# A fused graph, attention and expert kernel: the output bias moved to GpSimd, the softmax sums formed by products with ones

### What is the reference?

```python
# x: [128 batches, 128 tokens, 128], adj: [128, 128, 128], float32
x = x + gnn(layernorm(x), adj)
x = x + ffn(layernorm(x))

def gnn(x, adjacency):
    agg = epsilon * x + einsum('bnm,bmd->bnd', adjacency, x)
    h = silu(rmsnorm(agg @ W1 + b1, rms_weight))      # 512 wide
    return h @ W2 + b2                                # b2 is the bias of the second layer

def ffn(x):
    h = rmsnorm(x, ln1_w)
    q, k, v = rope(h @ wq.T), rope(h @ wk.T), h @ wv.T   # 4 heads of 32, 2 for k and v
    att = softmax(where(causal, q @ k.T / sqrt(32), -1e30))
    x = x + (att @ v) @ wo.T
    flat = rmsnorm(x, ln2_w)
    # router over 8 experts, the two best; gates normalised by their sum
    return x + sum_e gate_e * ((silu(flat @ w1[e].T) * (flat @ w3[e].T)) @ w2[e].T)
```

### What was edited?

GpSimd adds the bias `b2g` to the residual rows in place, one 128x512 operation for each group, before VectorE adds the graph output to them. The bias terms, their preparation on VectorE and the two bfloat16 products of each group are gone. In GpSimd's order the step `rstd_2` now stands ahead of the last of the eight scatters of a group. The exponentials no longer accumulate; TensorE multiplies the transposed probabilities by a 128x32 block of ones, once for each head, which gives the sums already transposed and repeated over the 32 rows of the head, and VectorE's reciprocal reads them from PSUM and writes `rsumT`.

```diff
+            def add_b2(a):
+                pool.wait_ge(S("ln1_done"), a + 1)
+                x1 = x1_of(a).rearrange("p (b d) -> p b d", b=PER_GROUP)
+                pool.tensor_tensor(x1, x1, b2g.unsqueeze(1).to_broadcast([128, PER_GROUP, DIM]), ALU.add
+                                   ).then_inc(S("b2_added"), 1)
...
-            pipelined(pool, [("D", tokens_step), ("D", sums_out), ("Z", rstd_1), ("A", rrms_1),
-                             ("B", ratio_2), ("Z", add_epsilon), ("B", ln_logits_out), ("D", scatter), ("A", rstd_2),
+            pipelined(pool, [("D", tokens_step), ("D", sums_out), ("A", add_b2), ("Z", rstd_1), ("A", rrms_1),
+                             ("B", ratio_2), ("Z", add_epsilon), ("B", ln_logits_out), ("D", scatter_most), ("A", rstd_2), ("D", scatter_last),
                              ("C", rrms_2)],
...
-                    act.wait_ge(S("rsum_done"), c)
                     for n in range(PER_GROUP):
                         last = act.activation(probs[:, h, n * 128:(n + 1) * 128], pb[1 + h][:, n * 128:(n + 1) * 128],
-                                              ACT.Exp, bias=neg_max[:, h, n:n + 1],
-                                              accum_out=prob_sums[:, n, h:h + 1])
+                                              ACT.Exp, bias=neg_max[:, h, n:n + 1])
...
-            def rsum_widen(c):
-                act.wait_ge(S("rsum_done"), c + 1)
-                act.wait_ge(S("rsumT_psum"), c)
-                act.copy(rsum_wide[:], rsum[:].unsqueeze(3).to_broadcast([128, PER_GROUP, HEADS, HEAD_DIM])
-                         ).then_inc(S("rsum_wide_done"), 1)
...
-            def rsumT_out(c):
-                act.wait_ge(S("rsumT_psum"), c + 1)
-                act.wait_ge(S("yT_done"), c)
-                act.copy(rsumT[:], pa[0][:]).then_inc(S("rsumT_done"), 1)
...
                 dve.wait_ge(S("gnn_psum"), 2 * a + half + 1)
+                dve.wait_ge(S("b2_added"), a + 1)
                 dve.tensor_tensor(x1, pa[half][:, 0:COLS // 2], x1, ALU.add).then_inc(S("x1_done"), 1)
...
             def sums_inverse(c):
-
-                dve.wait_ge(S("probs_done"), 4 * c + 4)
-                dve.wait_ge(S("rsum_wide_done"), c)
-                dve.reciprocal(rsum[:], prob_sums[:]).then_inc(S("rsum_done"), 1)
+                dve.wait_ge(S("sums_psum"), c + 1)
+                dve.reciprocal(rsumT[:], pa[0][:]).then_inc(S("rsumT_done"), 1)
...
-            middle = [("D", ranked), ("D", gates), ("D", slots), ("A", ms_out), ("C", yT_out), ("B", ropes_k),
+            middle = [("D", ranked), ("D", gates), ("D", slots), ("A", ms_out), ("C", sums_inverse), ("C", yT_out), ("B", ropes_k),
...
-            head = [("B", norm_2), ("C", probsT_out_0), ("C", sums_inverse), ("C", probsT_out_1), ("A", gram_product)]
+            head = [("B", norm_2), ("C", probsT_out_0), ("C", probsT_out_1), ("A", gram_product)]
...
             def gnn_out(a):
-                for half in range(2):
-                    pe.wait_ge(S("scaled_done"), 4 * a + 3 + half)
-                    pe.matmul(pa[half][:, 0:COLS // 2], sum_terms[:], b2_terms[:].rearrange("p r d -> p (r d)"),
-                              start=True, stop=False)
...
-                                         start=False, stop=(n % 2 == 1 and c == GNN_CHUNKS - 1))
+                                         start=(c == 0), stop=(c == GNN_CHUNKS - 1))
...
-            def rsum_turn(c, a):
+            def prob_sums(c, a):
                 if a is not None:
 
                     pe.wait_ge(S("gram_product_done"), a + 1)
-                pe.wait_ge(S("rsum_wide_done"), c + 1)
-                for n in range(PER_GROUP):
-                    last = pe.transpose(pa[0][:, cols(n)], rsum_wide[:, n, :, :].rearrange("p h d -> p (h d)"),
-                                        ident[:])
-                last.then_inc(S("rsumT_psum"), 1)
+                for h in range(HEADS):
+                    last = pe.matmul(pa[0][32 * h:32 * h + 32, :], ones[:, 0:HEAD_DIM], probsT[:, h, :], start=True, stop=True)
+                last.then_inc(S("sums_psum"), 1)
```

More of the change, by code:

```diff
@@ L100, in gnn_attention_moe @@
         b1g_sq = sb("b1g_sq", [128, GNN_CHUNKS])
[L101 to L104, removed]
         gram = sb("gram", [128, DIM])
@@ L160, in gnn_attention_moe @@
         probsT = sb("probsT", [128, HEADS, COLS])
-        prob_sums = sb("prob_sums", [128, PER_GROUP, HEADS])
-        rsum = sb("rsum", [128, PER_GROUP, HEADS])
-        rsum_wide = sb("rsum_wide", [128, PER_GROUP, HEADS, HEAD_DIM])
         rsumT = sb("rsumT", [128, COLS])
@@ L487, in rrms_2, with scatter_most, scatter_last @@
                                    ).then_inc(S("exponents_done"), 1)
-            def scatter(d):
+            def scatter_most(d):
                 scatter_first(d)
-                scatter_second(d)
+                scatter_choice(d, 1, range(PER_GROUP - 1))
+            def scatter_last(d):
+                scatter_choice(d, 1, range(PER_GROUP - 1, PER_GROUP))
             def scatter_first(d):
@@ L501, in scatter_second, with scatter_choice @@
                 scatter_choice(d, 1)
-            def scatter_choice(d, k):
-                for n in range(PER_GROUP):
+            def scatter_choice(d, k, batches=range(PER_GROUP)):
+                for n in batches:
                     pool.indirect_dma_start(t["sorted"][:],
@@ L524, in _ @@
                        ("C", sums_out), ("C", rrms_2), ("C", tokens_step), ("D", last_second)],
-                      first_steps=[("A", rrms_1), ("Z", rstd_1), ("Z", add_epsilon), ("A", rstd_2)],
+                      first_steps=[("A", rrms_1), ("Z", rstd_1), ("A", add_b2), ("Z", add_epsilon), ("A", rstd_2)],
                       once={0: gnn_weights})
@@ L674, in numerators @@
                 act.activation(numer8[:], exponents[:], ACT.Exp).then_inc(S("numer_done"), 1)
-            pipelined(act, [("C", exps_1), ("A", agg_out), ("C", exps_2), ("C", probsT_out), ("C", rsum_widen), ("B", hnT_out),
-                            ("D", numerators), ("D", flat_out), ("C", rsumT_out), ("C", ln2_out), ("Z", norm_1), ("B", v_out), ("A", silu_table),
+            pipelined(act, [("C", exps_1), ("A", agg_out), ("C", exps_2), ("C", probsT_out), ("B", hnT_out),
+                            ("D", numerators), ("D", flat_out), ("C", ln2_out), ("Z", norm_1), ("B", v_out), ("A", silu_table),
                             ("A", rrms_out), ("C", x2_squares), ("A", silus_1), ("A", silus_2)],
-                      [("C", exps_1), ("C", exps_2), ("C", probsT_out_2), ("C", rsum_widen), ("C", probsT_out_3),
-                       ("B", hnT_out), ("C", rsumT_out), ("D", numerators), ("D", flat_out), ("C", ln2_out), ("B", v_out),
+                      [("C", exps_1), ("C", exps_2), ("C", probsT_out_2), ("C", probsT_out_3),
+                       ("B", hnT_out), ("D", numerators), ("D", flat_out), ("C", ln2_out), ("B", v_out),
                        ("C", x2_squares)], once={1: other_weights})
@@ L732, in gram_weights @@
                                   ).then_inc(S("prep"), 1)
[L734 to L746, removed]
                 dve.wait_ge(attention_in, 16)
@@ L1066, in _ @@
                       ("Y", aggregates_1_ahead)]
-            head = [("B", norm_2), ("C", probsT_out_0), ("C", sums_inverse), ("C", probsT_out_1), ("A", gram_product)]
+            head = [("B", norm_2), ("C", probsT_out_0), ("C", probsT_out_1), ("A", gram_product)]
             pipelined(dve, head + middle,
-                      [("D", ranked_left), ("C", probsT_out_0), ("B", norm_2), ("C", sums_inverse), ("C", probsT_out_1),
-                       ("C", yT_out), ("D", slots), ("D", gates), ("B", ropes_k), ("B", ropes_q), ("B", q_sum),
+                      [("D", ranked_left), ("C", probsT_out_0), ("B", norm_2), ("C", probsT_out_1),
+                       ("C", sums_inverse), ("C", yT_out), ("D", slots), ("D", gates), ("B", ropes_k), ("B", ropes_q), ("B", q_sum),
                        ("C", x2_out), ("B", maxes_1), ("C", choose), ("C", choose_experts), ("B", maxes_2), ("C", ranked)],
@@ L1327, in _ @@
             pipelined(pe, [("Ac", aggregate), ("C", probs_turn_1), ("A", gram_aggregate), ("D", ranks), ("C", probs_turn_2),
-                           ("Bc", hn_turn), ("C", attend), ("Ca", rsum_turn), ("A", mean_square),
+                           ("Bc", hn_turn), ("C", attend), ("Ca", prob_sums), ("A", mean_square),
                            ("B", keys), ("Bd", values), ("B", queries), ("Ca", project), ("A", spread),
@@ L1331, in _ @@
                            ("A", gnn_out)],
-                      [("D", ranks_left), ("C", probs_turn_1), ("C", probs_turn_2), ("Bc", hn_turn), ("Ca", rsum_turn), ("C", attend),
+                      [("D", ranks_left), ("C", probs_turn_1), ("C", probs_turn_2), ("Bc", hn_turn), ("C", attend), ("Ca", prob_sums),
                        ("B", keys), ("B", queries), ("Bd", values), ("Ca", project), ("Ba", masks), ("B", scores),
```

### What did one profiled run look like?

One profiled execution on the slowest core, in us unless ns is written; L12 is line 12 of the kernel. 1 busy time (PEld: TensorE's weight loads), 2 busy tenths in 40 slices (PEclk: granted clock), 3 DMA queues, 4 the chain that ended last, 5 costly groups with the idle time before them and its releaser, 6 DMA issues. The chain is left out here.

```text
span 1375.7 us, 43982 instructions
## 1 busy us (share of the span) xinstructions
PE 1307.0 (95%) x11300; PEld 1093.8 (80%) x11301; DVE 942.1 (68%) x3210; ACT 1098.9 (80%) x2987; POOL 1026.9 (75%) x1179
## 2 busy tenths in 40 slices
PE   6999999999999999999997499999999999999996
PEld 4676767677766676767775399999999999999996
DVE  4789999999997999999987344444444444444443
ACT  2799999999997999999997477777777777777774
POOL 3378888888877888888886677777777777777775
PEclk9999999999998999999999699999999999999998
DMA  2712111111111111111211244444444444444443
GB/s 105 246 55 68 53 65 54 64 52 66 50 66 43 67 52 65 54 64 52 66 37 41 81 64 62 62 62 62 62 62 69 72 62 62 62 62 62 62 62 37
DMA packets 124181, 89.88 MB, mean 65 GB/s; under 512 B 17264, under 2 KB 111088, under 8 KB 123888
## 3 DMA queue, kind: packets, MB, share of 16 engines
q0 software_dynamic: 47072, 35.03, 17.9%
q1 hardware_dynamic: 76208, 53.23, 13.2%
q10 hardware_dynamic: 864, 1.19, 0.3%
HBM read 41.75 MB, written 47.64 MB: 65 GB/s over the span
## 5 line engine op out<-in xcount | busy, mean ns | idle before, releaser
L535 POOL DMA_INDIRECT out<-rope_q,token x270 | 420.1, 1556 | 158.2 <-issue 124.5
L696 ACT ACTIVATE hid<-w13e,attention_pack 128x768 f32 x270 | 252.6, 936 | 141.3 <-issue 132.9
L1105 DVE TENSOR_TENSOR probsT<-pb,probsT 128x384 f32<-128x384 f32 x270 | 150.5, 558 | 283.9 <-ACT probsT L711 278.7
L505 POOL DMA_INDIRECT sorted<-rows,slot x240 | 234.2, 976 | 81.8 <-issue 78.9
L1357 PE MATMUL pb<-tokT,hid 128*128 128x128 f32 x1620 | 229.9, 279 | 1.2 <-ACT tokT L703 1.0
L1362 PE MATMUL pb<-tokT,hid 128*128 128x128 f32 x1620 | 226.1, 276 | 0.0
L1357 PEld LDWEIGHTS pb<-tokT,hid 128*128 128x128 f32 x1620 | 203.7, 193 | 6.2 <-issue 2.2
L1362 PEld LDWEIGHTS pb<-tokT,hid 128*128 128x128 f32 x1620 | 203.8, 193 | 0.0
L610 ACT ACTIVATE probs<-pb,neg_max 128x128 f32<-128x128 f32 x512 | 182.3, 406 | 0.4
L711 ACT ACTIVATE probsT<-pb 128x384 f32<-128x384 f32 x270 | 127.1, 471 | 2.2 <-PE pb L1357 2.2
L1227 PEld LDWEIGHTS pa<-gnn_pack,hid 128*128 128x128 f32 x1024 | 116.7, 192 | 14.6 <-ACT hid L580 14.6
(11 more groups left out here) (208 smaller groups left out, 2713.7 us busy)
## 6 DMA issues: line engine op xcount, KB each, us to landing
probs<-sorted SPq DMA_DIRECT2D x270, 66.0 KB, 1.9
xs<-in_x SPq DMA_DIRECT2D x32, 256.0 KB, 2.6
adj_in<-in_adj SPq DMA_DIRECT2D x32, 256.0 KB, 2.8
out<-xs SPq DMA_DIRECT2D x32, 256.0 KB, 2.2
out<-rope_q,token POOLq DMA_INDIRECT x270, 3.3
sorted<-rows,slot POOLq DMA_INDIRECT x240, 2.3
w13e<-in_w13e SPq DMA_DIRECT2D x1, 3072.0 KB, 12.9
out<-zero_rows SPq DMA_DIRECT2D x1, 2048.0 KB, 22.6
```

What stands on the lines that cost most here:

```text
L505: pool.indirect_dma_start(t["sorted"][:], bass.IndirectOffsetOnAxis(ap=slot_of(d)[:, n, k:k + 1], axis=0), rows_of(d)[:, n, :], None).then ...
L535: pool.indirect_dma_start(t["out"][:], bass.IndirectOffsetOnAxis(ap=token[:, u:u + 1], axis=0), expert_out[:, u, :], None, compute_op=ALU. ...
L696: act.activation(w13[:, u % 2, :], w13e[:, bass.ds(expert, 1), :].rearrange("p e n -> p (e n)"), ACT.Copy, scale=norm2[:, 0:1]).then_inc(S ...
L1105: dve.tensor_tensor(hhT[:, u % 2, :], pb[2 + u % 2][:, 0:HID_WIDE], act_g[:, u % 2, :], ALU.mult).then_inc(S("hh_done"), 1)
```

### How fast was the old version?

| what | before |
|---|---|
| time, median of 3 runs | 1374.54 us (1373.41 to 1374.82) |
| the profiled execution: its own time, its span | 1377.54 us, 1375.7 us |
| busy: TensorE, ScalarE, GpSimd, VectorE | 1307.0, 1098.9, 1026.9, 942.1 us |
| granted TensorE clock, mean over the span | 0.982 |

### What was predicted before the run?

VectorE's work was taken to bound the first stage's turn: 21.0 - 0.24 + 3.0 = 23.8 us, plus 0.5 makes 24.3, 1.8 more than now. Over 31 turns, 1374.5 + 56 = 1430 us, range 1395 to 1468.

### What happened to the run time?

The kernel now needs 11.0% more time.

| what | after |
|---|---|
| time, median of 4 runs | 1524.61 us (1521.07 to 1529.97) |
| the profiled execution: its own time, its span | 1526.45 us, 1524.6 us |
| ratio to the kernel before, same chip | 1.110 (95% interval 1.106 to 1.114), 150.5 us slower than its 1374.1 us (median of four) |
| busy: TensorE, VectorE, GpSimd, ScalarE | 1343.8, 1084.8, 1043.6, 1036.4 us |
| granted TensorE clock, mean over the span | 0.955 |

The whole loss lies in the first stage: the second stage's first expert product starts at 780.9 us before and at 931.2 after, 150.3 us later, and from there to the end it takes 594.7 and 593.4 us. The line that gives the length of a turn is the wide reciprocal's own; here are the starts of two that follow one another, from the timeline of VectorE after (start, us, line, operation, inputs and outputs).

What follows compares the result with a forecast made beforehand.

Steps and rivals of the forecast that it cites:

- VectorE becomes the engine that sets the turn: First stage's loop: VectorE's work goes from 21.0 to 23.8 us a turn, more than the present 22.5 us turn.
- The wide reciprocal, 3.0 us from two small sizes: VectorE's reciprocal, 128x16 to 128x512: 3.0 us for 0.24, carried on from 178 ns (128x4) and 244 ns (128x16).
- Half a microsecond for idle time and for interference from GpSimd's new addition, together: VectorE's turn in the first stage: 0.5 us added to its 23.8 us of work, making 24.3 us.
- Most of the present idle time is swallowed: First stage's turn: most of VectorE's 1.5 us idle goes, since the other engines now wait for VectorE.
- GpSimd's power (variance to the -1/2) ahead of the last scatter removes a wait of VectorE at the head of the turn: Head of the first stage's turn: GpSimd's earlier power removes a wait; no separate size given.
- ScalarE's relief, held to be about 3 us and of no use while VectorE sets the turn: ScalarE loses 16 accumulator reads and two copies, some 3 us a turn; shows only if the wide reciprocal takes 0.68 us.
- TensorE taken as even: TensorE per turn: two short bias products and four transposes go, four products of 512 columns come; no net change.

### Why was the prediction wrong: the right engine, but a loss 2.7 times the forecast?

The forecast was 1430 us, 56 slower, in a range up to 1468. The kernel took 1524.6 us, 150.5 slower. The main cause is VectorE's work in a turn of the first stage's loop: it went from 20.99 to 25.61 us, the turn from 22.50 to 27.24, and there are about 31 turns (31 x 4.74 = 147 us). Of the 4.62 us of work, 3.10 are the wide reciprocal's, and 1.52 are VectorE operations held up by GpSimd's wide additions. The forecast had left 0.5 us for idle time and interference together, and they took 3.15.

- **VectorE becomes the engine that sets the turn: right.** With the sums' part of the change alone its work rose by 3.17 us and the turn by 3.52. With the whole change but a copy in the place of the wide reciprocal, its work fell by 3.09 and the turn by 3.14. With the bias addition moved behind GpSimd's next step they fell by 1.25 and 1.26.
- **The wide reciprocal, 3.0 us from two small sizes: nearly right.** It takes 3.34 us, 6.2 ns for each element beyond the 128x16 one's (3341 - 244 over 496), where 5.5 was taken. That is 0.34 us a turn. (An ordinary 128x512 operation, 681 ns, is 1.3 ns an element and not the "about 1" it was put at; no term rested on that.) The reciprocal is the greatest term of the loss: the kernel with a copy there took 1422.0 us, 102.6 less.
- **Half a microsecond for idle time and for interference from GpSimd's new addition, together: here the step failed.** Interference alone added 1.52 us. GpSimd has 128x512 additions of 1.27 us, and a VectorE operation that reads two tensors from SBUF does not end before such an addition does. Before, that hit one operation in a turn (1.07 us where 0.23 is its own time); after, it hit two gate operations (1.25 and 0.98 instead of 0.16 and 0.17) and a pair of additions for `kT` (1.87 instead of 1.41). The bias' part alone made the kernel 31.8 us slower, though GpSimd had room for it. With the addition moved behind GpSimd's next step, the whole change took 1486.2 us, 38.4 less. The rows to read were there before, an operation on 128x64 elements that took 1054 ns, beside one of the same size at 214 that has an input in PSUM (groups by line, 300 to 500 us):

```profile
L1012 DVE TENSOR_TENSOR rank<-rank,chosen 128x64 f32<-128x64 f32 x9 | 9.5, 1054 | 0.3
L1008 DVE TENSOR_TENSOR rank<-pb,list_end 128x64 f32<-128x64 f32 x9 | 1.9, 214 | 0.0
```

- **"Most of the present idle time is swallowed": wrong.** VectorE was without work for 1.51 us a turn before and 1.63 after. Of the 1.63, 0.47 is a wait for the hidden layer's products and 0.42 the one ahead of the attention norm; the rest is short gaps between operations. Together with interference and the reciprocal's size: 0.34 + 1.52 + 1.63 - 0.5 = 3.0 us, the turn's excess over the 24.3 us forecast (27.24 - 24.3 = 2.9, but for rounding).
- **GpSimd's power (variance to the -1/2) ahead of the last scatter removes a wait of VectorE at the head of the turn: the wait stayed.** VectorE stands 0.41 us ahead of the attention norm before and 0.42 after, and 0.41 with the bias' part alone, which has the earlier power too. The profile named GpSimd's power as its end before; with the power earlier the gap is the same. With the sums' part alone, where the power stands behind all the scatters, VectorE waits 0.63 us there, so beside the wide reciprocal the earlier power may save 0.2 us; that was not tried alone.
- **ScalarE's relief, held to be about 3 us and of no use while VectorE sets the turn: right in its use.** It was 1.95 us, from 21.05 to 19.10, and the turn does not show it.
- **TensorE taken as even: right for its work, not for its clock.** Behind the wide reciprocal TensorE waits 1.9 us for the output projection's input, and then the granted clock is about half for some microseconds, the 1.2 GHz level:

```profile
363.33 1.29 PE L1158 MATMUL pa<-attention_pack,yT 128*128 128x136 f32 x8 [1.88 <-DVE yT L935]
```

```profile
364.00:366.00 2.00, 2.00 (x10) 1.61 (x9) 1.96 (x3) 0.69 (x2) 0.53 (x1) 0.58 0.18 17
366.00:368.00 2.00, 1.21 (x3) 0.03 (x1) 2.00 (x7) 0.30 (x2) 0.00 (x0) 0.57 0.67 245
368.00:370.00 2.00, 1.95 (x6) 1.04 (x8) 2.00 (x6) 1.90 (x9) 1.32 (x2) 1.00 0.00 0
```

The last three are stretches of 2 us of the changed kernel (TensorE, its weight loads, VectorE, ScalarE, GpSimd, then the clock). The reciprocal alone does not bring the low clock: with the bias addition moved one step later it takes as long, TensorE's longest waits in a turn are 1.09 and 1.68 us, and the clock stays at 1.00. In the usual turn the low clock costs nothing that shows: VectorE is without work for 1.63 us with it, and for 1.62 in that kernel without it. Five turns of the changed kernel are longer, 28.1 to 29.0 us, 7.5 us together over the usual 27.24. In the one that starts at 413.64 VectorE waits 0.91 and 1.13 us for the hidden layer's products, where the usual turn has 0.47, and its clock is 0.88 against 0.94. But one of the five has the clock at 1.00 throughout, and the kernel before has two such turns as well, 6.6 us together over its usual 22.5. Here are the two of before, then that one of after:

```profile
396.65:422.26 25.61, 23.35 (x192) 17.23 (x191) 20.86 (x74) 21.71 (x71) 19.07 (x30) 0.92 0.18 59
422.26:448.24 25.98, 25.55 (x194) 17.58 (x194) 21.17 (x75) 20.66 (x68) 18.73 (x27) 0.88 0.13 44
```

```profile
469.73:497.80 28.07, 22.29 (x197) 15.53 (x198) 25.77 (x75) 19.11 (x51) 19.53 (x29) 1.00 0.15 47
```

So the long turns add about 1 us to the loss. The four executions of the changed kernel say the same of the clock: two with a mean granted clock of 0.977 and 0.979, close to the 0.982 of before, took 1522.8 and 1521.1 us, still 147 us or more above the 1374.1 of before, and two with 0.955 took 1526.5 and 1530.0. The lower clock went with at most 9 us more; that it caused them was not tested by a run.

### What carries over to other kernels?

When three engines of a loop are each 93% busy or more, taking work from one of them and giving it to another is no gain unless the receiver keeps less work than the rest. Add up each engine's work per turn, and do not count on the gaps between its operations to close: VectorE's came to between 1.5 and 1.9 us a turn in all six kernels. A reciprocal costs by the element, on 128x512 five times what a copy does (3.34 and 0.67 us), so invert before widening and not after. Before GpSimd is given a wide operation, look for tiny VectorE operations with two SBUF inputs and a microsecond's mean: they show what a wide GpSimd operation can cost VectorE, and the order of the lists of steps decides whether it falls on such operations or on those that read PSUM. Here moving one addition by one step in GpSimd's list was worth 38.4 us.

### What did the runs show of the hardware?

- A VectorE reciprocal took 178 ns for 128x4, 244 for 128x16 and 3341 for 128x512 elements; a copy of 128x512 from PSUM took 0.67 us, a product 0.69. The Trainium skill, "VectorE: DVE Perf Modes", section "First, the fixed hardware budget", describes the reciprocal as an iterative divide with a repeat count of 8. The traces show a time paid by the element, 6.2 ns for each beyond the small sizes; the 128x512 copy took 1.3.
- A VectorE operation with two SBUF inputs ended within 0.1 us of the end of the GpSimd addition it met, whatever its own size: 128x4, 128x8, 128x64. It goes the other way too. In the kernel with the bias addition later, VectorE's `kT` pair ran from 348.17 to 349.56 us, and GpSimd's addition of 128x4, usually 0.20 us, took 0.70, and its addition of 128x512, usually 1.27 us, took 1.82:

```profile
348.22 0.70 POOL L462 TENSOR_TENSOR ratio<-ln_rstd,var_rstd 128x4 f32<-128x4 f32 x1
348.88 1.82 POOL L401 TENSOR_TENSOR adj_eps<-adj_in,eps_ident 128x512 f32<-128x512 f32 x1
```

- VectorE's reciprocal of 128x512 out of PSUM and GpSimd's addition of 128x512 ran at the same time with neither held up (3.35 and 1.27 us).
